# A sandwich layer of linear attention and a ternary FFN: private PSUM banks, separate buffers in the second sweep, and F32 for four buffers of the rounding ladder

### Which function is being tuned?

```python
x = x + _layernorm(attn(_layernorm(x), W_in, b_in, W_out, b_out))
x = x + _layernorm(ffn(_layernorm(x), w_gate_up, w_down, norm_weight))

# attn(X), 4 batches x 4096 tokens x 2048 features
Q, K, V = split(X @ W_in.T + b_in)            # W_in 6144 x 2048
Q, K = rope(Q, 1024), rope(K, 1024)           # interleaved pairs, first 1024 features
A = sum over tokens of (K / max(norm(K), 1e-12)) * V
return (A[:, None, :] * Q) @ W_out.T + b_out + X

# ffn(x)
def activation_quant(x):
    scale = 127.0 / clip(max(abs(x), axis=-1), 1e-5)
    return clip(round(x * scale), -128, 127) / scale
def weight_quant(w):
    scale = 1.0 / clip(mean(abs(w)), 1e-5)
    return clip(round(w * scale), -1, 1) / scale
gate, up = split(activation_quant(rmsnorm(x)) @ weight_quant(w_gate_up).T)   # 5632 each
return activation_quant(square(relu(gate)) * up) @ weight_quant(w_down).T
```

### Which lines change?

PSUM banks are allocated by each phase for itself. A is added up in two SBUF buffers in turn, one PSUM group for each row tile, instead of in one PSUM group over the whole sweep. In sweep 2 the buffer with the normalized x goes; the apply is done on 512 elements at a time in the eviction of the output projection. The cosine and sine buffers are single, the bias is loaded in blocks, the squares write their unused output to `tmpB` instead of `hq`. The ladder's buffers s1, b, r0 and r1 lie in `xst` as F32 instead of BF16; vv and sgn stay BF16, in buffers of their own.

```diff
 # build_program: the eight shared PSUM banks go; each emit_* function allocates its own
-        pb = [st.enter_context(nc.psum_tensor(f"pb{i}", [128, 512], F32)) for i in range(8)]
...
-        g["A_sb"] = st.enter_context(nc.sbuf_tensor("A_sb", [128, 64], F32))
+        g["A_acc"] = [st.enter_context(nc.sbuf_tensor(f"A_acc{i}", [128, 64], F32))
+                      for i in range(2)]
...
 # emit_sweep1
-            def amm(h, fa=fa, last=last):
+            def amm(h):
...
-                                   start=(fa and dc == 0), stop=last, skip_group_check=True)
+                                   start=(dc == 0), stop=(dc == NDC - 1),
+                                   skip_group_check=True)
                 return ins
-            ev_am = P.op("tensor", amm, waits=[ev_f], inc="pe")
+            ev_am = P.op("tensor", amm, waits=[ev_f, a_rd_prev[0]], inc="pe")
+            ev_aa = P.op("vector", lambda h, tn=tn: h.tensor_add(
+                g["A_acc"][tn % 2][:, 0:16], g["A_acc"][(tn - 1) % 2][:, 0:16],
+                PA[:, 0:16]), waits=[ev_am], inc="ve")
+            a_rd_prev[0] = ev_aa
...
 # emit_sweep2: buffers
-    xlnA = ps.enter_context(nc.sbuf_tensor("s2_xln", [128, NTT * D], F32))
+    hqA = ps.enter_context(nc.sbuf_tensor("s2_hqA", [128, 32 * TS], BF16))
+    vvb = ps.enter_context(nc.sbuf_tensor("s2_vv", [128, D], BF16))
+    sgnb = ps.enter_context(nc.sbuf_tensor("s2_sgn", [128, D], BF16))
-    cs = [ps.enter_context(nc.sbuf_tensor(f"s2_cs{i}", [128, 512], F32)) for i in range(2)]
-    sn = [ps.enter_context(nc.sbuf_tensor(f"s2_sn{i}", [128, 512], F32)) for i in range(2)]
-    bout = ps.enter_context(nc.sbuf_tensor("s2_bout", [128, D], F32))
+    cs = [ps.enter_context(nc.sbuf_tensor("s2_cs0", [128, 512], F32))]
+    sn = [ps.enter_context(nc.sbuf_tensor("s2_sn0", [128, 512], F32))]
+    bout = [ps.enter_context(nc.sbuf_tensor(f"s2_bo{i}", [128, 512], F32)) for i in range(2)]
-    sejunk = hq[:].bitcast(F32)[:, 0:D]
+    sejunk = tmpB[:]
-    xst_b = xst[:].bitcast(BF16)
-    lad = {"a": tmpB, "vv": xst_b[:, 0:2048], "s1": xst_b[:, 2048:4096],
-           "b": xst_b[:, 4096:6144], "r0": xst_b[:, 6144:8192],
-           "r1": xst_b[:, 8192:10240], "sgn": xst_b[:, 10240:12288]}
+    lad = {"a": tmpB, "vv": vvb, "s1": xst[:, 0:D], "b": xst[:, D:2 * D],
+           "r0": xst[:, 2 * D:3 * D], "r1": xst[:, 3 * D:4 * D], "sgn": sgnb}
...
 # emit_sweep2: the squares (four places)
-                chain="s2jnk"))
+                chain="s2_tmpB"))
...
 # emit_sweep2: the layer norm's apply moves from the stage's start into the eviction
-        for tt in range(NTT):
-            ev_xln.append(P.op("vector", lambda h, tt=tt: h.tensor_scalar(
-                xlnA[:, tt * D:(tt + 1) * D], xst[:, tt * D:(tt + 1) * D],
-                stats[:, M1 + tt:M1 + tt + 1], stats[:, RS1 + tt:RS1 + tt + 1],
-                ALU.subtract, ALU.mult), waits=[ev_ch1, prev_qT_done[0]], inc="ve"))
...
-            pp = tt % 2
+            pp = 0
...
+            bb = oc2 % 2
+            ev_bo = P.op("sync", lambda h, oc2=oc2, bb=bb: h.dma_start(
+                bout[bb][:], inp["b_out_bc"][:, oc2 * 512:(oc2 + 1) * 512]),
+                waits=[prev_bo_done[bb]], inc="d1", inc_k=16)
...
+                ev_t1 = P.op("vector", lambda h, tt=tt, csl=csl: h.tensor_scalar(
+                    tmpA[:, 0:512], xst[:, tt * D + csl.start:tt * D + csl.stop],
+                    stats[:, M1 + tt:M1 + tt + 1], stats[:, RS1 + tt:RS1 + tt + 1],
+                    ALU.subtract, ALU.mult), waits=[ev_ch1], inc="ve", chain="s2_tmpA")
                 ev_e2 = P.op("vector", lambda h, tt=tt, csl=csl: h.tensor_add(
-                    att[:, tt * D + csl.start: tt * D + csl.stop], uh[:],
-                    xlnA[:, tt * D + csl.start: tt * D + csl.stop]),
-                    waits=[ev_e1, ev_xln[tt]], inc="ve", chain="s2_uh")
+                    att[:, tt * D + csl.start:tt * D + csl.stop], uh[:], tmpA[:, 0:512]),
+                    waits=[ev_e1, ev_t1], inc="ve", chain="s2_tmpA")
...
 # emit_sweep2: one of two identical memsets goes (two places), and one wait
             P.mset("vector", stats[:, T1_:T1_ + 64], 1.0)
-            P.mset("vector", stats[:, T1_:T1_ + 64], 1.0)
...
-                            ALU.mult), waits=[ev_mm, ev_h_sp.get((j - 1, tt))], inc="ve",
-                            chain="s2_uh")
+                            ALU.mult), waits=[ev_mm], inc="ve", chain="s2_uh")
```

More of the change, by code:

```diff
@@ L198, in build_program @@
         P.mset("vector", g["wconst"][:], 1.0)
-        P.mset("vector", g["A_sb"][:], 0.0)
+        P.mset("vector", g["A_acc"][0][:], 0.0)
+        P.mset("vector", g["A_acc"][1][:], 0.0)
         P.barrier()
@@ L204, in build_program @@
                 emit_wprep_hilo(nc, P, ps, inp["w_in"], scr["winT_hi"], scr["winT_lo"],
-                                rows=E, g=g, PTR=PTR, scale_col=None)
+                                rows=E, g=g, scale_col=None)
             P.barrier()
@@ L262, in build_program @@
             return nc
+        n_s1_tiles = (s1_jobs if s1_jobs is not None else 2 * NST) * NTT
         with contextlib.ExitStack() as ps:
             emit_wprep_hilo(nc, P, ps, inp["w_out"], scr["woutT_hi"], scr["woutT_lo"],
-                            rows=D, g=g, PTR=PTR, scale_col=g["A_sb"])
+                            rows=D, g=g, scale_col=g["A_acc"][n_s1_tiles % 2])
         P.barrier()
         with contextlib.ExitStack() as ps:
-            emit_sweep2(nc, P, ps, inp, scr, out, g, PMM, PTR)
+            emit_sweep2(nc, P, ps, inp, scr, out, g)
         P.barrier()
@@ L300, in emit_scratch_dump, with emit_wprep_hilo @@
     P.barrier()
-def emit_wprep_hilo(nc, P, ps, w_ap, out_hi, out_lo, rows, g, PTR, scale_col):
+def emit_wprep_hilo(nc, P, ps, w_ap, out_hi, out_lo, rows, g, scale_col):
+    PTR = [ps.enter_context(nc.psum_tensor(_nm("ptrf"), [128, 512], F32)) for i in range(2)]
     nec = rows // 128
@@ L355, in emit_wprep_hilo, with emit_ffn_means @@
     P.wait("gpsimd", ev_out)
-def emit_ffn_means(nc, P, ps, w_gu, w_dn, g, PMISC):
+def emit_ffn_means(nc, P, ps, w_gu, w_dn, g):
+    PMISC = ps.enter_context(nc.psum_tensor(_nm("pmisc"), [128, 512], F32))
     slab = ps.enter_context(nc.sbuf_tensor("mn_slab", [128, 2048], F32))
@@ L427, in emit_ffn_means, with emit_wprep_quant @@
         g["wconst"][:, 4:5], g["wconst"][:, 3:4], -1.0, None, ALU.mult), waits=[ev], inc="ve")
-def emit_wprep_quant(nc, P, ps, w_ap, out_q, rows, thr_pos, thr_neg, g, PTR, cols):
+def emit_wprep_quant(nc, P, ps, w_ap, out_q, rows, thr_pos, thr_neg, g, cols):
+    PTR = [ps.enter_context(nc.psum_tensor(_nm("ptrb"), [128, 1024], BF16)) for i in range(2)]
     nec = rows // 128
@@ L457, in emit_wprep_quant @@
             n_in = min(8, nec - gi * 8)
-            bank = PTR[(qgno[0] + gi) % 2][:].bitcast(BF16)
+            bank = PTR[(qgno[0] + gi) % 2][:]
             def tr(h, gi=gi, n_in=n_in, bank=bank):
@@ L539, in emit_quant_ladder, with emit_sweep1 @@
         xq_ap, b[:, 0:w], sgn[:, 0:w]), waits=[ev, ev_g], inc="ve")
-def emit_sweep1(nc, P, ps, inp, scr, g, PA, PMM, PTR, s1_jobs=None):
+def emit_sweep1(nc, P, ps, inp, scr, g, s1_jobs=None):
+    PMM = [ps.enter_context(nc.psum_tensor(_nm("pmm"), [128, 512], F32)) for i in range(4)]
+    PTR = [ps.enter_context(nc.psum_tensor(_nm("ptrf"), [128, 512], F32)) for i in range(2)]
+    PA = ps.enter_context(nc.psum_tensor(_nm("papart"), [128, 512], F32))
     xT_hi = ps.enter_context(nc.sbuf_tensor("s1_xT_hi", [128, NDC * TS], BF16))
@@ L559, in emit_sweep1 @@
     P.wait("scalar", [_ev])
-    first_A = [True]
     n_tiles_total = (NST + NST) * NTT
     tile_no = [0]
+    a_rd_prev = [None]
     tg = {}
@@ L765, in emit_sweep1 @@
             tile_no[0] += 1
-            last = tile_no[0] == n_tiles_total
-            fa = first_A[0]
-            first_A[0] = False
-            def amm(h, fa=fa, last=last):
+            tn = tile_no[0]
+            def amm(h):
                 ins = None
@@ L774, in amm, with emit_sweep2 @@
                                    g["ones_col"][:, 0:1],
-                                   start=(fa and dc == 0), stop=last, skip_group_check=True)
-                return ins
-            ev_am = P.op("tensor", amm, waits=[ev_f], inc="pe")
+                                   start=(dc == 0), stop=(dc == NDC - 1),
+                                   skip_group_check=True)
+                return ins
+            ev_am = P.op("tensor", amm, waits=[ev_f, a_rd_prev[0]], inc="pe")
[3 more added lines that the diff above has]
+            a_rd_prev[0] = ev_aa
             ev_am_prev = ev_am
             prev_kst_done[tt] = ev_am
-def emit_sweep2(nc, P, ps, inp, scr, out, g, PMM, PTR):
+def emit_sweep2(nc, P, ps, inp, scr, out, g):
+    PMM = [ps.enter_context(nc.psum_tensor(_nm("pmm"), [128, 512], F32)) for i in range(4)]
+    PTR = [ps.enter_context(nc.psum_tensor(_nm("ptrf"), [128, 512], F32)) for i in range(2)]
```

(79 more changed lines are left out.)

27 lines of the change are left out of this document (11 added, 16 removed).

### What does the profiler show before the change?

The page is one execution under the profiler, slowest core; times in us unless marked ns, Lnnn a source line. Parts: engine busy times, 40 slices in busy tenths (PEclk is TensorE's granted clock), DMA queues, the critical chain, the costliest instruction groups (busy, mean ns, idle before and its releaser), DMA issues.

```text
span 15336.5 us, 106956 instructions; the slowest of 8 cores (15154.2 to 15336.5 us)
## 1 busy us (share of the span) xinstructions
PE 7436.3 (48%) x32778; PEld 3419.2 (22%) x32778; DVE 3806.7 (25%) x4539; ACT 1356.6 (9%) x1165; POOL 209.5 (1%) x385
## 2 busy tenths in 40 slices
PE   2200011112978787877887624715472446245534
PEld 1100000001333333333333311202121222112211
DVE  1133211111010101011111124252425332433343
ACT  1100122221000000000000010010001000100000
POOL 0000000000000000000000000000000000000000
PEclk9999855555878898988988757857786778677767
DMA  4444444322223232322222231313131313231322
GB/s 130 143 143 143 125 113 113 107 90 93 87 78 92 82 94 85 94 82 83 82 90 82 74 106 41 118 52 108 41 116 59 105 44 109 64 105 47 97 71 83
DMA packets 1250049, 1408.13 MB, mean 92 GB/s; under 512 B 97248, under 2 KB 1162208, under 8 KB 1211872
## 3 DMA queue, kind: packets, MB, share of 16 engines
q1 hardware_dynamic: 1210144, 1185.26, 26.0%
q0 software_dynamic: 39360, 216.03, 4.0%
HBM read 1184.89 MB, written 216.01 MB: 91 GB/s over the span
## 4 chain that ended last, share of the span: by engine, by line
PE 36%; DMA 29%; DVE 21%; issue 9%; ACT 4%; SPq 1%; DVEq 1%; ACTq 0%; POOLq 0%; POOL 0%; PEldq 0%
PE pb L1061 9%; DMA s_wt<-winT_lo 7%; PE pb L691 6%; PE pb L695 5%; PE pb L693 5%; DVE s_xst L533 3%; PE pb L1162 3%; DMA mn_slab<-w_gu 3%; DMA wq_raw<-w_gu 3%; DVE mn_parts L380 2%; DVE s_xst L530 2%; DMA s_wt<-woutT_lo 2%; DMA wp_raw<-w_in 2%; DMA wq_raw<-w_dn 2%; ACT wq_sb L449 2%
## 5 line engine op out<-in xcount | busy, mean ns | idle before, releaser
L691 PE MATMUL pb<-s_wt,s_xT_hi 128*128 128x512 bf16 x5120 | 2033.0, 397 | 493.4 <-DMA s_wt<-winT_lo 208.4
L693 PE MATMUL pb<-s_wt,s_xT_hi 128*128 128x512 bf16 x5120 | 2034.0, 397 | 0.0
L695 PE MATMUL pb<-s_wt,s_xT_lo 128*128 128x512 bf16 x5120 | 2032.3, 397 | 0.0
L1061 PE MATMUL pb<-s_wt,s_qTh 128*128 128x512 bf16 x5632 | 1385.0, 408 | 542.5 <-DVE s_hb L1086 383.6
L464 PE MATMUL pb<-identb,wq_wq 128*128 128x128 bf16 x2112 | 213.4, 274 | 1768.7 <-DVE wq_wq L452 1748.8
L1061 PEld LDWEIGHTS pb<-s_wt,s_qTh 128*128 128x128 bf16 x5632 | 553.0, 103 | 1373.7 <-issue 972.3
L691 PEld LDWEIGHTS pb<-s_wt,s_xT_hi 128*128 128x128 bf16 x5120 | 514.1, 100 | 1460.0 <-issue 1082.4
L1139 PE MATMUL pb<-identb,s_hq 128*128 128x128 bf16 x704 | 79.2, 296 | 1373.7 <-DVE s_hq L538 1369.4
L695 PEld LDWEIGHTS pb<-s_wt,s_xT_lo 128*128 128x128 bf16 x5120 | 518.5, 101 | 665.8 <-issue 182.8
L327 PE MATMUL pb<-identf,wp_raw 128*128 128x128 f32 x1024 | 252.2, 424 | 823.8 <-DMA wp_raw<-w_in 480.3
L693 PEld LDWEIGHTS pb<-s_wt,s_xT_hi 128*128 128x128 bf16 x5120 | 516.2, 101 | 541.6 <-issue 153.0
(11 more groups left out here) (155 smaller groups left out, 6615.4 us busy)
## 6 DMA issues: line engine op xcount, KB each, us to landing
s_wt<-guT_q SPq DMA_DIRECT2D x1408, 128.0 KB, 2.1
s_wt<-winT_hi SPq DMA_DIRECT2D x1280, 128.0 KB, 2.1
s_wt<-winT_lo SPq DMA_DIRECT2D x1280, 128.0 KB, 2.2
mn_slab<-w_gu SPq DMA_DIRECT2D x88, 1024.0 KB, 4.8
wq_raw<-w_gu SPq DMA_DIRECT2D x16, 5632.0 KB, 25.8
s_wt<-dnT_q SPq DMA_DIRECT2D x704, 128.0 KB, 2.4
wp_raw<-w_in SPq DMA_DIRECT2D x16, 3072.0 KB, 15.2
mn_slab<-w_dn SPq DMA_DIRECT2D x44, 1024.0 KB, 4.8
```

The lines of the kernel that those rows point to most:

```text
L691: ins = h.matmul(PMM[tt][:], xT_hi[:, stsl], wt[ridx][:], start=(dc == 0), stop=False)
L693: ins = h.matmul(PMM[tt][:], xT_hi[:, stsl], wt[ridx + 1][:], start=False, stop=False)
L695: ins = h.matmul(PMM[tt][:], xT_lo[:, stsl], wt[ridx][:], start=False, stop=(dc == NDC - 1))
L1061: ins = h.matmul(PMM[tt][:], qT_hi[:, stsl], wt[r1_][:], start=(dc == 0), stop=(dc == NDC - 1))
```

### How long did it take before?

| | before |
|---|---|
| device time, median of 2 runs | 15606.08 us (15532.16 to 15680.01) |
| the profiled execution's own time | 15338.4 us |
| span of its slowest core | 15336.5 us |
| TensorE matmul busy | 7436.3 us (48%) |
| VectorE busy | 3806.7 us (25%) |
| ScalarE busy | 1356.6 us (9%) |
| mean granted TensorE clock, slowest core | 0.777 of full speed |
| chain that ended last | PE 36%, DMA 29%, DVE 21%, issue 9%, ACT 4% |

### Faster or slower?

The kernel now needs 6.1% more time.

The changed kernel is slower: 16456.28 us (median of 11 runs, 16214.72 to 16618.35) against 15531.74 us for the kernel before (10 runs, 15337.82 to 15923.22), a ratio of 1.0606 with a 95% interval of 1.0512 to 1.0701. The medians are over all runs; the ratio leaves out those in which one die showed a lower granted clock than the other.

The account below looks back on a forecast made before the run. VectorE's ladders were taken to bound the second sweep: 832 us from F32 steps plus small terms made about +845 us on 15,606 us, set somewhat lower at 16,410 us because the profiled run beat the median; range 16,180 to 16,600 us.

Parts of the forecast that it names:

- The ladder bounds the second sweep: Second sweep: VectorE alone bounds the kernel; TensorE can neither transpose nor multiply until a ladder's last step is done.
- Nine steps at +1.07 us and eight at +0.53 us: Rounding ladders: F32 operands lengthen nine tensor-tensor and eight tensor-scalar steps, 9.6 and 4.3 us a ladder, 832 us in all.
- the two prices named for the tensor-scalar step: Ladder's tensor-scalar steps in F32, from 694 ns: 1227 ns with immediates or 1342 ns with column operands.
- The layer norm's apply: Second sweep: four 2048-element applies a pass go (-21 us); 64 quarter-width ones come between eviction and next matmul (+32 us).
- The small terms: Additions to A, single rope buffer and junk buffer cost some 10 us; dropped memsets and waits return under 10 us.
- the prediction's sum: Whole kernel: ladder's 832 us with the apply and small terms, about +845 us.
- The 10 us put down for the additions to A and the other buffers: 32 additions to A, the single rope buffer and the square's new junk buffer: some 10 us more.
- The clock might give the loss back: Matmuls behind TensorE's longer rests: near 2.4 GHz they could return the whole loss, ending near 15,600 us; little expected.
- The F32 step might run at the BF16 rate: Ladder's F32 tensor-tensor step could run at the BF16 rate, ending near 15,900 us; no separate chance given.

### Why was the prediction right, with a surplus of 80 us?

The main cause of the measured outcome is the type of four buffers of the rounding ladder, the chain of 17 VectorE steps, each on the result of the one before, that rounds the activations ahead of each FFN product; the second sweep runs 64 of them. As F32 they take each tensor-tensor step of 2048 elements from 1225 to 2292 ns and each tensor-scalar step from 694 to 1227 ns, and TensorE waited for the ladders 2893.2 us instead of 2060.6 us on core 0. With BF16 put back alone the kernel took 15484.79 us (ratio 1.0035 to the kernel before), with F32 put alone into the kernel before it took 16236.77 us (ratio 1.0559).

- **The ladder bounds the second sweep, and every step of it is on the path.** Right. With F32 put alone into the kernel before, TensorE's waits for the ladder grew by 833.8 us and the second sweep by 832.7 us on core 0. A ladder lengthened by other means, with BF16 steps done twice, took 911.2 us more of the waits and, on the four cores compared, 867 to 909 us more of the sweep.
- **Nine steps at +1.07 us and eight at +0.53 us in each of 64 ladders, 832 us.** Right: the waits grew by 832.6 us. Of the two prices named for the tensor-scalar step, the one with immediates held (1227 ns). The steps of 1536 elements cost what three quarters gave (958 to 1758 ns, 560 to 960 ns). The Trainium skill, page VectorE: DVE Perf Modes, section The perf-mode tier table, gives 1224 and 2293 ns for a tensor-tensor step of 2048 elements in BF16 and F32, and 693 and 1227 ns for a tensor-scalar one; this trace agrees.
- **The layer norm's apply: 21 us less at the start of a pass, 32 us more in the eviction.** Mis-sized: the wait for rope fell by 28.0 us and that for the output projection's eviction rose by 21.4 us, so these two waits give back some 7 us where a loss of 11 was put down. The cosine and sine buffers, now single, act on the first of them too and were not tested alone. The 512-element apply takes 536 ns, but TensorE waits only 12 times for the eviction, between the blocks of a pass, since the last of each is followed by VectorE's own work.
- **The small terms, in which "dropped memsets and waits give back under 10 us", and no other wait was priced.** This is the step that failed. The change also adds a wait to each eviction of a gate block out of PSUM, on the eviction before it, and the prediction's sum had no term for it. With it four evictions take 3.33 us instead of 2.73 us, TensorE waited 30.1 us more for them, and the matmuls behind took 416 ns instead of 408, 38.3 us more: 68 us together. That, less the 18 us of the apply above, comes within 1 us of the 51 us by which the 896.2 us that the second sweep grew on core 0 exceed the predicted 845 us. With that one wait taken out of the changed kernel, the matmuls took 409 ns and the sweep fell from 7146.1 to 7063.3 us on core 0 and from 7121.9 to 7070.3 us on core 1; with the wait alone put into the kernel before, they took 417 ns. The 10 us put down for the additions to A and the other buffers were not tested alone. The measured 925 us are 80 above the sum; the interval of the ratio (some 795 to 1089 us) is too wide to say more of the remainder.
- **The clock might give the loss back.** It did not. The mean granted clock of core 0 fell from 0.777 to 0.767, and in the second sweep from 0.74 to 0.71, because the added time is rest: inside a ladder it stands at 0.50, the lower level (1.2 GHz), and in the product behind at 0.97, nearly the 2.4 GHz level, in both kernels. One stretch inside a ladder and one in the product, kernel before and then after; the columns after the stretch are the busy time and instructions of PE, PEld, DVE, ACT and POOL, then clock, DMA share and GB/s:

```profile
10150.00:10200.00 50.00, 0.00 (x0) 0.00 (x0) 31.83 (x39) 7.79 (x4) 0.00 (x0) 0.50 0.09 36
10450.00:10500.00 50.00, 44.49 (x189) 17.04 (x188) 2.73 (x4) 0.00 (x0) 0.00 (x0) 0.97 0.41 124
```

```profile
10150.00:10200.00 50.00, 0.00 (x0) 0.00 (x0) 39.50 (x26) 3.04 (x2) 0.00 (x0) 0.50 0.05 16
...
10650.00:10700.00 50.00, 42.78 (x182) 16.50 (x181) 2.73 (x4) 0.00 (x0) 0.00 (x0) 0.97 0.39 119
```

  Inside a ladder the clock was at the lower level before too, and the longer rests changed nothing behind them: with F32 put alone into the kernel before the gate and up matmuls took 407 ns, against 408 ns.
- **The F32 step might run at the BF16 rate.** It did not; even a single F32 operand among BF16 ones gave 2292 ns, and with b alone in F32 the kernel took 16372.75 us (ratio 1.056).
- **The time.** 16,410 us was given, with 16,180 to 16,600 us; 16,456 us was measured. The base was a little lower than taken (15,532 instead of 15,606 us) and the step a little higher (925 instead of about 804 us), so two errors of opposite sign partly cancel, and the number came out closer than its parts: that much is luck.

### What carries over to other kernels?

In a chain of elementwise steps that another engine waits for, look up what type each buffer has before anything else: the price is the difference in a step's own duration between the types, times the number of steps, and here it reached the end nearly in full. A single wider operand was enough to make a step slow, so a mixed chain cost almost as much as one that was wide throughout (2865.4 us of waiting against 2893.2 us). Read a large refactoring for every added wait, not only for added work: three waits of 0.2 us each in front of each of 44 matmul groups were worth more, 68 us, than the move of the whole layer norm apply.

### What did the runs show of the hardware?

- A tensor-tensor step with two BF16 tensors and one F32 among input and output took 2292 ns at 2048 elements, exactly as with three F32 tensors. A tensor-scalar step from BF16 to F32 took 1227 ns, as from F32 to F32. The Trainium skill, page VectorE: DVE Perf Modes, section What auto-detection actually checks, has every tensor at 16 bits as the condition for the packed rate; the trace agrees.
- Four evictions of 512 F32 elements from PSUM overlap when nothing is between them (2.73 us for four of 743 ns each) and no longer do when each waits for the last (3.33 us for four of 751 ns). The Trainium skill, page VectorE: DVE Perf Modes, section The DRAIN you can't avoid, reports eight copies that took the same time with a semaphore after each as with one after the last only. These evictions signal a semaphore in both kernels; what the changed one adds is that each waits for the one before it, and that cost 0.2 us for each hand-over, so for such evictions the measurement decides.
- Pauses of TensorE that grew from 2.99 to 3.68 us in the mean (131.6 and 161.7 us over 44 of them) made the 5632 matmuls behind them 8 ns slower in the mean: the shortest took 376 ns, the median 379 ns, the longest 634 ns in both kernels, and the mean granted clock between 9600 and 10000 us fell from 0.87 to 0.83 on core 0 (0.84 with the wait alone in the kernel before; 0.86 in the same stage, 9730 to 10130 us, with the wait taken out of the changed kernel). Rests some 200 us longer in each pass, in the kernel before with F32 ladders alone, left the matmuls at 407 ns and that clock at 0.87. The Trainium skill, page TensorE: Matmul & The Clock Gate, section A second HAM failure mode: psum-queue depth-cycling, describes short idle times between groups of matmuls that make the clock swing while the median stays at 379 ns; the median here is 379 ns in all kernels, as it says.
